# Mixture matmuls of 512 columns in place of 504, with eight columns of zeros

### What does this kernel compute?

```
def _L0_ffn_ref(x, w_gate, w1, w2, w3, w_sg, w_su, w_sd):
    # x (128, 63, 128); 64 experts of inner width 64; one shared expert of inner width 256
    scores = xf @ w_gate.T
    top_vals, top_idx = jax.lax.top_k(scores, 6)
    comb = zeros.at[rows, top_idx].set(softmax(top_vals))
    x1 = silu(einsum('td,eid->tei', xf, w1))
    x3 = einsum('td,eid->tei', xf, w3)
    y = einsum('tei,eid->ted', x1 * x3, w2)
    routed = einsum('ted,te->td', y, comb)
    shared = silu(xf @ w_sg.T) * (xf @ w_su.T) @ w_sd.T
    return routed + shared
h = tokens(x)
h = h + attention(layernorm(h))
h = h + _L0_ffn_ref(layernorm(h), ...)
```

### What does the change do?

The tiles that the nine matmuls stream (x_hi, x_lo, hid_hi, hid_lo) become 512 columns wide. Columns 504 to 511 are set to zero once, by four memsets on VectorE, and TensorE waits for these. All nine matmuls of a round then stream 512 columns and write 512 columns of PSUM. The other engines still read and write 504 columns of each tile. There are 16 x 34 x 9 = 4896 such matmuls.

```diff
+GW = 512
...
-        x_hi = sb("x_hi", [P, GT], F32R)
-        x_lo = sb("x_lo", [P, GT], F32R)
+        x_hi = sb("x_hi", [P, GW], F32R)
+        x_lo = sb("x_lo", [P, GW], F32R)
...
-        hid_hi = sb("hid_hi", [P, HID_SLOTS, GT], F32R)
-        hid_lo = sb("hid_lo", [P, HID_SLOTS, GT], F32R)
+        hid_hi = sb("hid_hi", [P, HID_SLOTS, GW], F32R)
+        hid_lo = sb("hid_lo", [P, HID_SLOTS, GW], F32R)
...
-                nc.scalar.activation(x_hi[:], x2n[:], ACT.Copy).then_inc(s_xhi, 1)
+                nc.scalar.activation(x_hi[:, 0:GT], x2n[:], ACT.Copy).then_inc(s_xhi, 1)
...
+            for tile in (x_hi, x_lo):
+                nc.vector.memset(tile[:, GT:GW].bitcast(F32), 0.0).then_inc(s_pad, 1)
+            for tile in (hid_hi, hid_lo):
+                nc.vector.memset(tile[:, :, GT:GW].bitcast(F32), 0.0).then_inc(s_pad, 1)
...
-                o = x1_ps[:, q % 2, 0:GT]
+                o = x1_ps[:, q % 2, 0:GW]
                 nc.tensor.matmul(o, w(0, q, w_hi), x_hi[:], start=True, stop=False)
                 nc.tensor.matmul(o, w(0, q, w_lo), x_hi[:], start=False, stop=False)
...
-                o = x3_ps[:, X3_SLOT[q], 0:GT]
+                o = x3_ps[:, X3_SLOT[q], 0:GW]
...
                 if q == 0:
+                    pe.wait_ge(s_pad, 4)
                     pe.wait_ge(s_xhi, g + 1)
...
-                o = y_ps[:, 0:GT]
+                o = y_ps[:, 0:GW]
```

More of the change, by code:

```diff
@@ L219, in audio_tower @@
         s_ready = sem("s_ready")
+        s_pad = sem("s_pad")
         s_qk = sem("s_qk")
@@ L621, in high_part @@
                 k = HID_SLOT[q]
-                nc.scalar.activation(hid_hi[:, k, :], x3_ps[:, X3_SLOT[q], 0:GT], ACT.Copy).then_inc(s_hi, 1)
+                nc.scalar.activation(hid_hi[:, k, 0:GT], x3_ps[:, X3_SLOT[q], 0:GT], ACT.Copy).then_inc(s_hi, 1)
             NAMES = ("xnT", "pT", "exp", "x2T", "score", "gexp", "combT")
@@ L889, in x_low @@
                 dve.wait_ge(s_xhi, g + 1)
-                nc.vector.tensor_tensor(x_lo[:], x2n[:], x_hi[:].bitcast(F32), ALU.subtract).then_inc(s_xlo, 1)
+                nc.vector.tensor_tensor(x_lo[:, 0:GT], x2n[:], x_hi[:, 0:GT].bitcast(F32), ALU.subtract).then_inc(s_xlo, 1)
             def hidden(g, q):
@@ L907, in low_part @@
                 k = HID_SLOT[q]
-                nc.vector.tensor_tensor(hid_lo[:, k, :], x3_ps[:, X3_SLOT[q], 0:GT], hid_hi[:, k, :].bitcast(F32),
+                nc.vector.tensor_tensor(hid_lo[:, k, 0:GT], x3_ps[:, X3_SLOT[q], 0:GT], hid_hi[:, k, 0:GT].bitcast(F32),
                                         ALU.subtract).then_inc(s_lo, 1)
@@ L1096, in x1_lo @@
             def x1_lo(g, q):
-                nc.tensor.matmul(x1_ps[:, q % 2, 0:GT], w(0, q, w_hi), x_lo[:], start=False,
+                nc.tensor.matmul(x1_ps[:, q % 2, 0:GW], w(0, q, w_hi), x_lo[:], start=False,
                                  stop=True).then_inc(s_x1, 1)
             def x3_lo(g, q):
-                nc.tensor.matmul(x3_ps[:, X3_SLOT[q], 0:GT], w(1, q, w_hi), x_lo[:], start=False,
+                nc.tensor.matmul(x3_ps[:, X3_SLOT[q], 0:GW], w(1, q, w_hi), x_lo[:], start=False,
                                  stop=True).then_inc(s_x3, 1)
```

### What did one profiled run look like?

How to read it: one execution, slowest core, us unless ns; L and a number is a source line. 1 busy time by engine, 2 the same in 40 slices (tenths; PEclk the granted TensorE clock), 3 DMA queues, 4 the chain that set the end, 5 groups by cost and what they waited for, 6 DMA issues and landing times.

```text
span 1732.6 us, 30467 instructions
## 1 busy us (share of the span) xinstructions
PE 1698.8 (98%) x7912; PEld 1397.0 (81%) x7912; DVE 1296.2 (75%) x2993; ACT 839.2 (48%) x1475; POOL 978.0 (56%) x1108
## 2 busy tenths in 40 slices
PE   6999999999979999999999999999999999999998
PEld 4888888888868888888888888888888888888887
DVE  8888888888646777777777777777777777777765
ACT  2111111111025666666666566666656666666654
POOL 5666666665315555555655555565555555565555
PEclk9999999999989999999999999999999999999999
DMA  3000110000024545455455545544554554454453
GB/s 96 29 28 28 28 28 28 28 19 11 16 57 103 121 109 128 107 122 128 107 117 113 126 106 125 125 105 114 120 121 111 126 118 109 108 130 113 110 129 79
DMA packets 104360, 157.16 MB, mean 91 GB/s; under 512 B 11180, under 2 KB 101548, under 8 KB 104336
## 3 DMA queue, kind: packets, MB, share of 16 engines
q1 hardware_dynamic: 104336, 156.87, 38.6%
HBM read 146.49 MB, written 10.32 MB: 91 GB/s over the span
## 4 chain that ended last, share of the span: by engine, by line
PE 96%; DVE 2%; issue 1%; DMA 1%; ACT 0%; SPq 0%; POOL 0%; POOLq 0%; DVEq 0%
PE x_ps L1087 7%; PE x_ps L1093 7%; PE y_ps L1127 7%; PE y_ps L1126 7%; PE x_ps L1101 7%; PE x_ps L1097 7%; PE y_ps L1129 7%; PE x_ps L1088 7%; PE x_ps L1094 7%; PE u_ps L952 7%; PE u_ps L954 7%; PE u_ps L953 7%; PE u_ps L974 3%; PE pa L1031 3%; PE ta_ps L961 2%; PE pa L1036 1%
## 5 line engine op out<-in xcount | busy, mean ns | idle before, releaser
L493 POOL TENSOR_TENSOR scaled<-sig,cbb 128x504 f32<-128x504 f32 x512 | 656.9, 1288 | 533.0 <-ACT sig L616 467.8
L903 DVE TENSOR_TENSOR x_ps<-x_ps,scaled 128x504 f32<-128x504 f32 x512 | 351.0, 688 | 278.0 <-POOL scaled L493 276.1
L616 ACT ACTIVATE sig<-x_ps 128x504 f32<-128x504 f32 x544 | 322.6, 593 | 226.2 <-PE x_ps L1097 191.6
L622 ACT ACTIVATE hid_hi<-x_ps 128x504 fp32r<-128x504 f32 x544 | 322.1, 592 | 219.9 <-DVE x_ps L903 203.1
L908 DVE TENSOR_TENSOR hid_lo<-x_ps,hid_hi 128x504 fp32r<-128x504 f32 x544 | 365.6, 672 | 20.2 <-ACT hid_hi L622 18.6
L1087 PE MATMUL x_ps<-x_hi,w_hi 128*128 128x504 f32 x544 | 229.6, 422 | 1.6
L1093 PE MATMUL x_ps<-x_hi,w_hi 128*128 128x504 f32 x544 | 213.6, 393 | 7.3 <-DVE hid_lo L908 7.3
L526 ACT ACTIVATE at_hi<-ta_ps 128x512 fp32r<-128x512 f32 x63 | 37.7, 598 | 376.0 <-PE t_ps L963 376.0
L1097 PE MATMUL x_ps<-x_lo,w_hi 128*128 128x504 f32 x544 | 213.0, 391 | 0.0
L1127 PE MATMUL y_ps<-hid_hi,w_lo 128*128 128x504 f32 x544 | 212.8, 391 | 0.0
L1126 PE MATMUL y_ps<-hid_hi,w_hi 128*128 128x504 f32 x544 | 212.8, 391 | 0.0
(11 more groups left out here) (131 smaller groups left out, 2443.2 us busy)
## 6 DMA issues: line engine op xcount, KB each, us to landing
cbb<-routing_weights SPq DMA_DIRECT2D x254, 504.0 KB, 6.0
chunk<-ffw SPq DMA_DIRECT2D x16, 408.0 KB, 3.2
h_tokens<-h_sb SPq DMA_DIRECT2D x63, 64.0 KB, 1.5
out<-y_sb SPq DMA_DIRECT2D x32, 126.0 KB
h_tok<-h_tokens SPq DMA_DIRECT2D x30, 126.0 KB
routing_weights<-combT SPq DMA_DIRECT2D x32, 63.0 KB, 2.1
ws_raw<-wt SPq DMA_DIRECT2D x2, 512.0 KB, 6.0
ws_more<-wt SPq DMA_DIRECT2D x2, 512.0 KB, 8.0
```

Source lines behind the costliest of these rows:

```text
L493: nc.gpsimd.tensor_tensor(scaled[:, q % 2, :], sig[:, q % 2, :], cbb[:, k % 2, (q - 2) % BATCH, :], ALU.mult).then_inc(s_sc, 1)
L903: nc.vector.tensor_tensor(hid, hid, factor, ALU.mult).then_inc(s_h, 1)
```

### How fast was the old version?

| | |
|---|---|
| time, median of 3 | 1735.31 us |
| profiled execution, its own time | 1734.41 us |
| its span | 1732.6 us |
| TensorE matmul busy | 1698.8 us (98%), granted clock 0.996 |
| TensorE weight load busy | 1397.0 us (81%), 188 ns a load in the mixture |
| VectorE, ScalarE, GpSimd busy | 1296.2 us, 839.2 us, 978.0 us |
| chain that ended last | PE 96%, DVE 2%, issue 1%, DMA 1% |
| from 1000 to 1200 us | PE busy 199.68 us, clock 1.00 |

### Did it help?

About level: a run takes 0.46% more time than it did.

The kernel with the change takes 1742.75 us (median of 6 runs, 1741.41 to 1743.70), the kernel before on the same chip 1735.18 us (6 runs, 1732.90 to 1735.69). The ratio is 1.0046 with a 95% interval of 1.0036 to 1.0057: 7.6 us slower. The profiled execution's span is 1740.8 us.

A forecast was written before the change was run, and what follows sets the result against it. The prediction took TensorE to bound the kernel in the mixture: 4896 matmuls at 227.5 instead of 228.2 ns give -3.4 us, plus 0.4 us for memsets and wait, so 1735.3 becomes 1732.3 us, 8 times in 10 between 1726 and 1740.

The forecast's parts named there:

- TensorE bounds the mixture: Mixture: its matmuls follow each other with no idle time, so each nanosecond between two is paid 4896 times.
- 512 columns come at 227.5 ns: First stage: 512-column matmuls come every 227.5 ns, against 228.2 ns for the mixture's 504, so widening adds no distance.
- rounder addresses: First stage: its 512-column tiles start on rounder addresses than 504-column tiles and slots, perhaps the source of the 0.7 ns.
- The sum of -3.0 us: Whole kernel: 4896 x (227.5 - 228.2) ns = -3.4 us, plus 0.4 us, from 1735.3 to 1732.3 us.
- The 0.4 us for the memsets: Run once: the four memsets and the wait for them add 0.4 us.
- The way to the other side: Mixture: matmuls cost their columns, distance grows by 512/504, 17.7 us more, to 1753 us; slower by over 0.2%: chance 0.17.
- The weight load with its handover: Mixture matmuls: one candidate for what sets the distance, which does not follow the columns at 504 and 512; no size given.
- A count of the 64-byte pieces: Follow-up experiments' guess: a matmul pays 6.7 ns per 64-byte piece touched; 512 columns touch 32 aligned, 33 from 32 bytes off.

### Why was the prediction wrong?

The forecast was 1732.3 us, 1726 to 1740, from the step that nine 512-column matmuls would follow each other at the distance that 512-column matmuls have in the first stage. The kernel took 1742.75 us.

- **The cause of the outcome.** After the change the tiles hid_hi and hid_lo start 32 bytes beside a multiple of 64, in every slot, and a matmul that streams 512 fp32 columns from there holds up the next by some 6 ns. There are 3 x 544 of them. With 32 unused bytes put ahead of hid_hi, and nothing else altered, the changed kernel fell from 1742.75 to 1731.66 us. Each compared with the kernel before measured beside it, +7.6 us became -2.5 us: 10.0 us, more than the whole loss. The other way round, moving x_hi and x_lo 32 bytes off as well gave 1756.96 us. Why a start 32 bytes off costs 512 columns this, and 504 columns nothing (1728.05 us with all four tiles 32 bytes off, 1728.83 us with all aligned), stays open.
- **TensorE bounds the mixture, and every nanosecond of distance counts 4896 times.** Right. The mean distance grew by 1.9 ns from 228.3 to 230.2 ns over the traces, 9 us on that count, and TensorE's busy time by 8.6 us.
- **512 columns come at 227.5 ns, read from the first stage.** This is the step that failed: the distance was carried over to all nine matmuls without a look at where their tiles would start. The number is right for moving tiles as the first stage has them, all at multiples of 64 bytes: with all tiles so aligned the mixture has 227.8 ns behind up and 227.4 ns behind down matmuls. The prediction even named the "rounder addresses" of that stage, and took for granted that wider tiles would get them. Widening a tile rounds the distance between its slots, not the address at which the first slot starts. That followed from all that lies ahead of it, and came to 178272 = 2785.5 x 64. In the changed kernel the up matmuls measured 228.7 ns, the down matmuls 233.4 ns instead of 227.5.
- **The sum of -3.0 us.** It comes out for the kernel with aligned hidden tiles: 1731.66 against 1734.11 us before on the same chip, -2.5 us. So the term that was missing is the hidden tiles' offset, 10.0 us. But -2.5 us is itself the net of two terms that the sum didn't have, 5.3 us gained by the tiles' layout and 2.8 us lost by the eight columns (below), so some luck is in its closeness. The 0.4 us for the memsets cost nothing that the trace shows: they took 0.3 us of VectorE's time at 472 us, and TensorE has no idle time put down to them.
- **The way to the other side: each matmul is paid by its columns, 17.7 us more.** Slower is how it ended, but not in that way. From aligned tiles the kernel takes 1728.83 us with 504 columns and 1731.66 us with 512: the eight columns cost 2.8 us, 0.6 ns a matmul.
- **"The weight load with its handover" as what sets the distance.** The weight load doesn't hold it at 227 ns: with seven of nine matmuls at 496 columns the mean distance was 224.3 ns and the kernel took 1716.91 us, 11.9 us less than with 504, with weight loads as long as before.

The parts, from the kernel before: 5.3 us gained by tiles of 512 that all start at a multiple of 64, with 504 columns still streamed (1734.11 to 1728.83); 2.8 us lost by streaming 512 (to 1731.66). The hidden tiles' true offset then costs 11.1 us by the times as they stand (to 1742.75), 10.0 us when the 1.1 us by which the kernel before differed between the two comparisons are taken off.

The Trainium skill, "TensorE: Matmul & The Clock Gate", section "Back-to-back issue gap", gives an isolated gap of N / 2.4 + 2.5 ns with a warm clock; as an estimate from that formula, 504 columns would take 212.5 ns and 512 columns 215.8, 3.3 ns apart. The traces differ: with 4-byte operands, a weight load before each matmul and the granted clock at 1.00, 504 and 512 columns came at 227.0 and 227.7 ns from aligned tiles, and an offset of 32 bytes made 233 ns of 512. Between 504 and 496 columns alone was something like its slope seen (3.1 ns).

### What carries over to other kernels?

Where a stream of matmuls bounds a kernel, print the start addresses of the moving tiles and compare matmuls of the same shape by the tile that they stream: two groups of one shape that differ by some ns, with the same neighbours and no idle time, are a reason to suspect the address. Padding a tile to a round width is only half of aligning it; look at its start as well (here 512 columns were fast from a multiple of 64 bytes and slow from 32 beside one), and look again when any tile ahead of it changes size. The eight extra columns bought nothing here: with the same aligned tiles, streaming 504 was 2.8 us faster than streaming 512. A distance read in one stage may be carried to another only together with the layout of its tiles.

### What did the runs show of the hardware that was not expected?

- For fp32r matmuls of 512 columns the offset of the moving tile within 64 bytes matters: 227 ns between starts at 0, 233 ns at 32 bytes. For 504 columns 0 and 32 bytes are alike (226.9 and 226.7 ns in a stretch of 39), and 48 bytes cost 1.1 ns.
- Distances at 227 ns are very even (with 504 columns from aligned tiles 3962 of 4599 are 226 or 227 ns), and they don't follow the columns in proportion: from 504 to 512 columns the kernel pays 0.6 ns a matmul, from 496 to 504 it pays 3.1 ns. What sets this stays open. A count of the 64-byte pieces that a moving tile touches foretold that 512 columns alone suffer from 32 bytes, and missed the sizes: 21.8 us expected and 14.2 us measured for the x tiles moved 32 bytes off, 25.3 us and 11.9 us for 496 columns, 25 us and 5.5 us for 48 bytes.
- The kernel before is slower by 5 to 6 us than either 504-column layout in which all tiles have the same offset (1734.11 against 1728.83 us with all at 0; 1734.36 against 1728.05 us with all at 32 bytes). A mixture of both offsets is not seen to cost it from one matmul to the next: in the trace of the kernel before, the mean distance is 228.6 ns where both matmuls stream from offset 0, 227.6 ns where both stream from 32, and 227.9 and 228.7 ns where the offset goes from 0 to 32 and back. Even the pairs with one offset miss the 227.0 ns of the uniform layout. What costs it stays open; the slots' stride also went from 2016 to 2048 bytes, and neither was tried by itself.
- The Trainium skill, "SBUF — State Buffer", section "Specifications (TRN2)", speaks of 16-byte cachelines. The traces here need more than that: 0 and 32 bytes are both multiples of 16, and yet 512 columns differ by 6 ns between them.
